# Self-attention with queries and keys projected transposed and regrouped by transfers, in a fused four-layer kernel

### Which function is being tuned?

```python
x = L0(x, ctx)    # causal cross-attention, layer norm, feed-forward
x = L1(x, ctx)    # scores * weights, masked; output projection, layer norm
x = L2(x, ctx)    # block-diagonal projections, feed-forward
# L3
xn = rms_norm(x, attn_norm_w)
q, k, v = split(xn @ to_qkv_w, 3)          # each [b, 16 heads, n, 64]
def rope(t):                               # neighbouring features form a pair
    z = t.reshape(t.shape[:-1] + (-1, 2))
    rh = stack([-z[..., 1], z[..., 0]], -1).reshape(t.shape)
    return t * cos + rh * sin
q, k = rope(q), rope(k)
kf = concatenate([k_extra, persist, k], 2) # 16 memory + 16 persistent + own keys
vf = concatenate([v_extra, persist, v], 2)
scores = einsum('bhid,bhjd->bhij', q, kf) * 64 ** -0.5
probs = softmax(where(mask, scores, -1e30))
x = x + merge_heads(einsum('bhij,bhjd->bhid', probs, vf)) @ to_out_w
x = x + (silu(g) * a) @ ff_w2 + ff_b2      # a, g from rms_norm(x) @ ff_w1 + ff_b1
```

### What was edited?

In A3 the columns of the q and k weights are permuted to even features, then odd features, in blocks of 128, and are now the stationary operand, so that q and k leave TensorE transposed. VectorE multiplies them by transposed cosine and sine tables, and GpSimd forms even and odd results by a subtraction and an addition. Sixteen transfers a batch from SBUF to SBUF then put the 64 features of each head together in qF and kF; the transposes of q and k and their copies out of PSUM are gone. The projections run two batches ahead instead of one, P's transposes come right after the scores, the persistent part of the output comes after the local one, and the values have two PSUM banks. Ahead of A2 and in F2 the tables, the memory keys and the weights are laid out for this; A2's loads no longer wait for the store of the memory values. In A1 ScalarE forms the block keys in four instructions straight from PSUM, where GpSimd did it from a copy in SBUF, and VectorE keeps the values earlier.

```diff
+            def block_keys(b):
+                act.wait_ge(k_made.sem(b), k_made.count(ph, b))
+                wait_earlier(act, s_made, ph, b, 2)
+                for h in range(QH):
+                    ins = nc.scalar.activation(kblk_s[b.par][:, h * C:(h + 1) * C], k_col_bank[:, K_COL:K_COL + C], ACT.Identity,
+                                               bias=key_bias_rows[:, h:h + 1], scale=rowmask[:, h:h + 1])
+                ins.then_inc(kblk_made.sem(b), 1)
...
                 if has(2):
-                    keep_k(b + 2)
+                    block_keys(b + 2) if weighted else keep_k(b + 2)
...
                     normalise(b + -1)
                 if has(1):
-                    mask(b + 1, 1)
+                    keep_v(b + 1)
                 if has(-2):
                     sums(b + -2)
                 if has(1):
-                    peak_masked(b + 1, 1)
+                    mask(b + 1, 1)
                 if has(-2):
                     statistics(b + -2)
                 if has(1):
-                    keep_v(b + 1)
+                    peak_masked(b + 1, 1)
                 if has(-2):
                     aggregate(b + -2)
...
-        q_bank, k_bank = bank[0:2]
-        k_turn, q_turn = bank[2:4]
+        rope_bank = bank[0:2]
+        p_bank, x_bank = bank[2], bank[2]
+        vo_banks = (bank[6], bank[3])
+        out3_bank = bank[7]
         s_view = two[:].rearrange("p (r n) -> p r n", n=512)[:, :, 0:HC * KEYS].rearrange("p r (c k) -> p r c k", k=KEYS)
-        vo_bank, out3_bank = bank[6], bank[7]
-        HALF = 2 * HC * KH
         P_COL, PM_COL = 128, 256
-        IN = {"q": q_bank, "k": k_bank}
+        BLOCKS, F = H // 4, KH // 2
+        QPERM = {"q": HD3, "k": 2 * HD3}
+        def key_place(c):
+            return c % 2 * BLOCKS + c // 2
         def self_sync(sp):
             def tokens(ap, b):
                 return at(ap, b).rearrange("b t d -> (b t) d")
+            def gather(b, what, eo):
+                done = q3_turned if what == "q" else k3_turned
+                sp.wait_ge(done.sem(b), done.count(ph3, b, eo))
+                src = turned[what][eo].rearrange("p (n t) -> p n t", t=T)
+                for h in range(4):
+                    rows = slice(h % 2 * KH + eo * F, h % 2 * KH + (eo + 1) * F)
+                    if what == "q":
+                        dst = qF[b.par][rows, :].rearrange("p (n c t) -> p n c t", c=2, t=T)[:, :, h // 2]
+                        sp.dma_start(dst, src[h * F:(h + 1) * F]).then_inc(qF_loaded.sem(b), 16)
+                    else:
+                        dst = kF[b.par][rows, :].rearrange("p (c n k) -> p c n k", c=2, k=KEYS)[:, h // 2, :, 0:SEG]
+                        sp.dma_start(dst, turned[what][eo].rearrange("p (n k) -> p n k", k=SEG)[h * F:(h + 1) * F]).then_inc(kF_loaded.sem(b), 16)
+            def gather_both(b, what):
+                for eo in range(2):
+                    gather(b, what, eo)
...
             def step(b, has):
-                if has(3):
-                    n = b + 3
...
                 if has(1):
-                    n = b + 1
...
+                    gather_both(b + 1, "k")
+                if has(4):
+                    load_x(b + 4)
+                if has(1):
+                    load_vom(b + 1)
+                    load_residual(b + 1)
                 if has(-1):
                     sp.wait_ge(out3_taken.sem(b + -1), out3_taken.count(ph3, b + -1, 1))
                     sp.dma_start(tokens(target[ph3], b + -1), y_s[(b + -1).par][:]).then_inc(y3_stored.sem(b + -1), 16)
+                if has(2):
+                    gather_both(b + 2, "q")
             return NB, step
...
-            def project(b, what, h):
-                col = "qk".index(what) * HD3 + h * HALF
-                if what == "q" and h == 0:
+            def project(b, what):
+                if what == "q":
                     pe.wait_ge(xnT_kept.sem(b), xnT_kept.count(ph3, b))
-                old, old_h = half_before(b, h)
-                if old.exists:
...
+                old, old_what = (b, "q") if what == "k" else (b + -1, "k")
+                for eo in range(2):
+                    if old.exists:
+                        pe.wait_ge(roped[old_what].sem(old), roped[old_what].count(ph3, old, eo))
+                    for n in range(BLOCKS):
+                        col = QPERM[what] + (eo * BLOCKS + n) * 128
+                        mm = nc.tensor.matmul(rope_bank[eo][:, n * T:(n + 1) * T], wqkv[:, col:col + 128], xnT_s[b.lap], start=True, stop=True)
+                    mm.then_inc(made[what].sem(b), 1)
             def scores(b, h):
-                pe.wait_ge(qT3_kept.sem(b), qT3_kept.count(ph3, b, h))
-                pe.wait_ge(kT3_kept.sem(b), kT3_kept.count(ph3, b, h))
-                pe.wait_ge(kmem_placed.sem(b), kmem_placed.count(ph3, b, h))
+                if h == 0:
+                    pe.wait_ge(qF_loaded.sem(b), qF_loaded.count(ph3, b))
+                    pe.wait_ge(kF_loaded.sem(b), kF_loaded.count(ph3, b))
+                    pe.wait_ge(kmem_placed.sem(b), kmem_placed.count(ph3, b))
                 old, old_h = half_before(b, h)
                 if old.exists:
                     pe.wait_ge(shifted3.sem(old), shifted3.count(ph3, old, old_h))
...
-                            first = (2 * c + g) * KEYS
+                            pair = h * HC + c
+                            tok, key = pair * T + g * SEG, (2 * key_place(pair) + g) * KEYS
                             mm = nc.tensor.matmul(bank[4 + r][g * SEG:(g + 1) * SEG, c * KEYS:(c + 1) * KEYS],
-                                                  qT_s3[h][rows, c * T + g * SEG:c * T + (g + 1) * SEG], kTx_s[h][rows, first:first + KEYS],
+                                                  qF[b.par][rows, tok:tok + SEG], kF[b.par][rows, key:key + KEYS],
                                                   start=False, stop=(c == HC - 1), skip_group_check=True)
                 mm.then_inc(s3_made.sem(b), 1)
...
                     last = Batch(GROUPS // 2 - 1, 1)
                     pe.wait_ge(ft_made.sem(last), ft_made.count("F2", last))
-                if g:
-                    pe.wait_ge(vo_kept.sem(b), vo_kept.count(ph3, b, 2 * h))
-                else:
-                    old, old_h = half_before(b, h)
-                    if old.exists:
-                        pe.wait_ge(vo_kept.sem(old), vo_kept.count(ph3, old, 2 * old_h + 1))
+                old, old_h = half_before(b, h)
+                if old.exists:
+                    pe.wait_ge(vo_kept.sem(old), vo_kept.count(ph3, old, 2 * old_h + g))
                 for r in range(2):
-                    mm = nc.tensor.matmul(vo_bank[r * SEG:(r + 1) * SEG, :], xnT_s[b.par][:, g * SEG:(g + 1) * SEG],
+                    mm = nc.tensor.matmul(vo_banks[g][r * SEG:(r + 1) * SEG, :], xnT_s[b.lap][:, g * SEG:(g + 1) * SEG],
                                           wvo[:, (2 * h + r) * HC * D:(2 * h + r + 1) * HC * D], start=True, stop=True)
...
                 if later:
-                    pe.wait_ge(kT3_kept.sem(later[0]), kT3_kept.count(ph3, *later))
+                    pe.wait_ge(xnT_kept.sem(later), xnT_kept.count(ph3, later))
                 for c in range(HC):
-                    mm = nc.tensor.transpose(k_turn[:, c * T:(c + 1) * T], pn_s[h][:, c * T:(c + 1) * T], ident[:])
+                    mm = nc.tensor.transpose(p_bank[:, c * T:(c + 1) * T], pn_s[h][:, c * T:(c + 1) * T], ident[:])
                 mm.then_inc(pT3_made.sem(b), 1)
                 old, old_h = half_before(b, h)
...
                     mm = nc.tensor.transpose(out3_bank[0:H, PM_COL:PM_COL + T], pm_s[b.par][:], ident[:])
                 mm.then_inc(pp3_made.sem(b), 1)
-            def attend_persistent(b, h):
-                pe.wait_ge(pp3_kept.sem(b), pp3_kept.count(ph3, b, h))
...
             def attend_local(b, h):
                 pe.wait_ge(pT3_kept.sem(b), pT3_kept.count(ph3, b, h))
                 pe.wait_ge(vo_kept.sem(b), vo_kept.count(ph3, b, 2 * h + 1))
+                pe.wait_ge(pp3_kept.sem(b), pp3_kept.count(ph3, b, h))
                 for c in range(HC):
                     for g in range(T // SEG):
-                        mm = nc.tensor.matmul(out3_bank[g * SEG:(g + 1) * SEG, 0:D], pT_s3[h][:, c * T + g * SEG:c * T + (g + 1) * SEG],
-                                              vo_s[h][:, (g * HC + c) * D:(g * HC + c + 1) * D],
-                                              start=False, stop=(c == HC - 1), skip_group_check=True)
-                mm.then_inc(out3_made.sem(b), 1)
+                        nc.tensor.matmul(out3_bank[g * SEG:(g + 1) * SEG, 0:D], pT_s3[h][:, c * T + g * SEG:c * T + (g + 1) * SEG],
+                                         vo_s[h][:, (g * HC + c) * D:(g * HC + c + 1) * D],
+                                         start=(c == 0), stop=False, skip_group_check=True)
+            def attend_persistent(b, h):
+                if h == 1:
```

(193 more changed lines are left out.)

103 lines of the change are left out of this document (43 added, 60 removed).

### Where does the old version spend its time?

How to read it: one execution, slowest core, us unless ns; L and a number is a source line. 1 busy time by engine, 2 the same in 40 slices (tenths; PEclk the granted TensorE clock), 3 DMA queues, 4 the chain that set the end, 5 groups by cost and what they waited for, 6 DMA issues and landing times. The chain is left out here.

```text
span 2743.7 us, 82027 instructions
## 1 busy us (share of the span) xinstructions
PE 2500.9 (91%) x26108; PEld 1758.8 (64%) x26108; DVE 1876.2 (68%) x4255; ACT 1588.2 (58%) x3469; POOL 1596.7 (58%) x2566
## 2 busy tenths in 40 slices
PE   7999999967777778999989899999999999999899
PEld 4666667955565556777768755555555555555587
DVE  5666661178888865777765667777777777777566
ACT  4777775556666655777764445555555555555433
POOL 2555553168888873555666755555555555555432
PEclk9999999989999998999999999999999999999999
DMA  4111112254544421221112200000000000000021
GB/s 116 38 38 38 38 36 60 66 152 146 149 142 143 149 84 37 46 46 46 46 41 68 63 12 15 12 15 12 14 13 12 15 12 14 13 12 14 18 59 54
DMA packets 229771, 144.42 MB, mean 53 GB/s; under 512 B 58864, under 2 KB 220657, under 8 KB 229489
## 3 DMA queue, kind: packets, MB, share of 16 engines
q1 hardware_dynamic: 229680, 143.27, 18.8%
HBM read 113.29 MB, written 29.88 MB: 52 GB/s over the span
## 5 line engine op out<-in xcount | busy, mean ns | idle before, releaser
L1632 POOL TENSOR_TENSOR sb_region<-sb_region 128x512 f32<-128x512 f32 x256 | 326.8, 1277 | 421.4 <-DVE sb_region L1559 420.0
L658 PE MATMUL bank<-sb_ident,sb_region 128*77 128x128 f32 x3072 | 414.4, 278 | 83.4 <-ACT sb_pT L746 83.4
L746 ACT ACTIVATE sb_pT<-bank 77x1024 f32<-77x1024 f32 x384 | 390.3, 1016 | 105.2 <-PE bank L658 105.2
L658 PEld LDWEIGHTS bank<-sb_ident,sb_region 128*77 128x77 f32 x3072 | 351.1, 151 | 136.9 <-issue 135.6
L842 DVE TENSOR_REDUCE sb_max<-bank 128x8 f32<-128x616 f32 x256 | 203.5, 795 | 207.1 <-PE bank L640 116.4
L1497 ACT ACTIVATE sb_region<-bank 128x512 f32<-128x512 f32 x256 | 153.0, 598 | 268.3 <-PE bank L1404 268.3
L741 ACT ACTIVATE sb_region<-sb_region 128x616 f32<-128x616 f32 x384 | 275.1, 716 | 8.5 <-POOL sb_region L979 6.2
L1404 PE MATMUL bank<-sb_wvo,sb_region 128*64 128x512 f32 x1024 | 275.6, 617 | 0.7 <-ACT sb_region L1497 0.7
L674 PE MATMUL bank<-sb_pT,sb_v 77*32 77x128 f32 x6144 | 247.8, 279 | 23.8 <-DVE sb_t L911 19.8
L1352 PE MATMUL bank<-sb_wqkv,sb_region 128*128 128x512 f32 x512 | 264.2, 599 | 0.4 <-ACT sb_region L1522 0.4
L674 PEld LDWEIGHTS bank<-sb_pT,sb_v 77*32 77x32 f32 x6144 | 145.7, 109 | 141.1 <-issue 92.3
(11 more groups left out here) (178 smaller groups left out, 5809.4 us busy)
## 6 DMA issues: line engine op xcount, KB each, us to landing
sb_region<-in_side SPq DMA_DIRECT2D x64, 616.0 KB, 3.8
scratch_after_A<-sb_y SPq DMA_DIRECT2D x256, 64.0 KB, 1.7
sb_fx<-scratch_after_A SPq DMA_DIRECT2D x96, 128.0 KB, 2.1
sb_mask<-in_mask SPq DMA_DIRECT2D x64, 154.0 KB, 2.3
sb_x<-scratch_after_F SPq DMA_DIRECT2D x128, 64.0 KB, 1.8
sb_ctx<-in_ctxT SPq DMA_DIRECT2D x192, 38.5 KB, 1.9
sb_x<-in_x SPq DMA_DIRECT2D x64, 64.0 KB, 1.8
sb_xr<-in_x SPq DMA_DIRECT2D x64, 64.0 KB, 1.8
```

What stands on the lines that cost most here:

```text
L658: mm = nc.tensor.transpose(two[0:C, h * T:(h + 1) * T], p_s[b.par][:, head * C:(head + 1) * C], ident[:])
L746: nc.scalar.activation(pT_s[k][:], two[0:C, :], ACT.Copy).then_inc(pT_kept.sem(b), 1)
L1632: nc.gpsimd.tensor_tensor(turned[what][h][:], ropeC[what][h][:], ropeS[what][h][:], ALU.add).then_inc(added.sem(b), 1)
```

### How long did it take before?

| | |
|---|---|
| time, median of 3 runs (lowest to highest) | 2749.97 us (2748.81 to 2752.29) |
| profiled execution: its time, its span | 2745.54 us, 2743.7 us |
| PE, TensorE matmul | 2500.9 us busy, 91% of the span |
| PEld, TensorE weight load | 1758.8 us, 64% |
| DVE, VectorE | 1876.2 us, 68% |
| ACT, ScalarE | 1588.2 us, 58% |
| POOL, GpSimd | 1596.7 us, 58% |
| DMA, share of 16 engines | 18.8% |

### What happened to the run time?

Change in run time: -5.3%.

The changed kernel takes 2604.31 us (median of 3 runs, 2601.15 to 2606.06) against 2749.97 us. The ratio is 0.9468 with a 95% interval of 0.945 to 0.9487: it is 5.3% faster. The profiled execution has a span of 2599.3 us, 144.4 us less than before.

The account below looks back on a forecast made before the run. The prediction took the self-attention stage (A3) to be bound by TensorE. Its terms: 2750 - 130 (transposes) + 5 (projections) + 10 (waits) + 10 (pipeline, tables) - 5 (cross stages) = 2640 us, 2595 to 2705 in 8 cases of 10.

Parts of the forecast that it names:

- TensorE's sum: TensorE's work in A3: 2.04 us a batch less for transposes, 130 us in all; projections 5 us more in all.
- The allowances: Added time: 10 us for new waits, and 10 us for the longer pipeline and the permuted weights and angles.
- new waits in the softmax chain: In A3, softmax chain over VectorE, ScalarE and GpSimd estimated at 6 us against a half of 6.8; 10 us allowed.
- Filling and draining the longer pipeline: The longer pipeline of A3, together with the permuted weights and angles, was put at 10 us more.
- the term that was mis-sized: Moves in the cross stages, ahead of A3, were put at 5 us less.
- VectorE did not drop: In A3, two sine multiplications of 415 ns become one of about 690; VectorE falls from some 11.5 to 10.9 us a batch.
- The transfers: In A3, 1 MB more a batch takes 4 us, perhaps 8 in pieces of 256 bytes, within a batch.
- The danger named in the forecast: In A3, 16 transfers through one queue take say 17 us a batch, TensorE waits, kernel about 2840 us; slower 0.11.

### Why the prediction held, and where its steps missed

The forecast was 2640 us, with a range of 2595 to 2705, and 2604.31 us was measured. The gain was 146 us where 110 was expected. Of the 36 us between them 22 are the stages before A3, 10 are waits that did not come, and the rest is small.

**The main cause.** In A3 TensorE was busy 849 of 850 us before and 749.93 of 750 us after, so a microsecond of its work is a microsecond of time. The stretch before:

```profile
1650.00:2500.00 850.00, 849.04 (x8611) 502.38 (x8613) 638.90 (x1360) 438.30 (x982) 490.89 (x708) 1.00 0.05 13
```

The change took 16 transposes of q and k from each of 64 batches, 2.04 us a batch. A3 lost 120.6 us, and TensorE's busy time in it 123.9. With eight transposes put back into every half of a batch, and nothing else, the kernel took 2712.9 us, 109 of the 146 us lost again.

**TensorE's sum.** It was forecast as -2.04 us for the transposes and +0.08 us for the projections as 16 small matmuls. From scores to scores, away from the ends of A3, a batch took 15.61 us before and 13.61 after, a step of 2.00 us, or 128 us in 64 batches. The projections cost +0.14 us (1.79 us a half against 2 x 0.86). Two terms were not seen and cancelled: P's transposes now come right behind the scores and take 0.59 us a half and not 0.44, +0.30 us a batch; and shorter joints elsewhere (the transpose of x 0.26 to 0.11 us, the first mask matmuls of a batch's half 0.33 to 0.22, the values 1.91 to 1.87) give about as much back. That the sum came out within 0.04 us a batch is thus in part luck. The 0.15 us of P's transposes is the price of the first transposes behind the scores, since with eight others put ahead of them these took 1.02 us and P's were back at 0.44. So the 16 transposes of q and k were worth 2 x 0.87 us a batch, 111 us, and not the 130 us of the forecast.

**The allowances.** Ten microseconds for new waits in the softmax chain were not needed, as TensorE had none between the ends of A3. Filling and draining the longer pipeline cost 7.4 us (A3 less 64 batches at the times above: 17.7 us before, 25.1 after), within the 10 put down for it and for the permuted tables.

**The stages before A3: the term that was mis-sized.** A gain of 5 us was put down for them and 27 came. In A1, VectorE's new order brings the copy of the values and the sums of an earlier batch ahead of the second mask, and ScalarE forms the block keys; A1 took 425.6 us in place of 440.8. With the block keys left on GpSimd, and VectorE's new order alone, A1 took 427.7 us and the kernel 2603.58. So the new order gave some 13 of the 15 us, and the block keys' move nothing that can be told from chance. In a stretch of 360 us before, TensorE had waited 30.9 us for the copy and 18.9 us for the sums. Both waits went, but others ahead of the scores grew from 2.8 to 45.9 us, so which of the two moves gave the gain stays open. With the block keys on ScalarE the new order is needed, though: with VectorE's old order the kernel took 2679.97 us, at a granted clock of 0.92 in place of 1.00 in the same stretch, and why it is that much was not isolated. In F2, 5.0 us came mostly from a store of the memory values that the loads no longer wait for. The chain of waits before had it:

```profile
1440.38 4.25 DMA scratch_vomem<-sb_vomem
```

A2 gave 6 to 7 us, for which no cause was isolated.

**VectorE did not drop.** It was to fall from 11.5 to 10.9 us a batch, as two multiplications by the sine became one, and stayed at 11.7 (638.9 us busy in 850 before, 642.5 in 750 after). The step took two multiplications by the sine as 2 x 415 ns, but those are latencies that overlap: before, a pair took 0.75 us of time, and the one in its place takes 0.68, so four a batch give 0.3 us and not 0.6. The sum of squares, once a batch, took more than that back: its mean went from 555 to 1014 ns. It cost nothing, as VectorE was not the limit.

**The transfers: right in bytes, wrong in the resource.** The forecast had the DMA engines busy for 4 us a batch, perhaps 8, and the rise of the share from 0.05 to 0.38 is 4.5 us of 13.6. But what runs out first is SyncE's time to issue. The changed kernel's timeline of SyncE's queue, over one batch:

```profile
2006.69 5.22 SPq L1343 DMA_DIRECT2D sb_kF<-sb_region  x8
2012.31 0.34 SPq L1364 DMA_DIRECT2D sb_x<-scratch_after_F  x1
2012.95 0.34 SPq L1352 DMA_DIRECT2D sb_vom<-scratch_vomem  x1
2013.55 0.34 SPq L1357 DMA_DIRECT2D sb_xb<-scratch_after_F  x1
2014.10 0.36 SPq L1376 DMA_DIRECT2D scratch_after_A<-sb_y  x1
2014.71 5.17 SPq L1340 DMA_DIRECT2D sb_pT<-sb_region  x8
```

The 16 transfers hold it for 10.4 us, and with the other four at 2.3 us (what they and the gaps between them take where the queue has no rest) it is taken for about 12.7 of 13.6 us. The danger named in the forecast, that the transfers take 17 us a batch and the kernel 2840 us, did not come. But the room was under 1 us a batch by this estimate, and not the 5 us or more that the bytes would have left. With every one of the 16 issued twice the kernel took 3241 us at a DMA share of 0.40; with the same bytes and pieces once more in two transfers it took 2782 us at a share of 0.60. The Trainium skill, "Perfetto Trace Analysis", section "What 'DMA-bound' means", reads a solid row of DMA slices on the issuing engine's sequencer track as the generation of descriptors and not the movement of data. The trace agrees in so far as that, with every transfer issued twice, SyncE's row was solid at 0.65 us a transfer while the DMA engines were 40% busy.

### What carries over to other kernels?

Where one engine is busy all the time, take the change of its work from the chain of waits, which has what instructions take together, and not from their means. Price transfers twice, as bytes on the DMA engines and as issues on the engine that issues them; here 16 of 64 KB filled SyncE for 10.4 us of 13.6 us while the DMA engines were busy for 5. And test parts of a change in pairs as well as alone: the block keys' move was worth nothing that could be measured, but it made the new order on VectorE indispensable.

### What was not expected of the hardware?

**The price of a transfer's issue depends on its shape.** A load of 64 KB in 128 rows holds SyncE for 0.34 us. One of the regrouping transfers, also 64 KB, from 32 partitions to 32, holds it for 0.60 us, in pieces of 512 bytes (q) as of 256 (k, twice as many). A transfer of 512 KB over 128 partitions in 1024 or 2048 pieces holds it for 0.65 us. So the cost does not follow the bytes. What it follows was not isolated.

**VectorE's sum of squares stretched.** It reads x twice from SBUF. All its durations in A3 (ns, minimum, median, maximum), of the kernel before and the changed one:

```profile
L1587 DVE CUSTOM_DVE_ANT_0 sb_region<-sb_x x51: 331/423/1029, 1712.3 to 2492.3; 128x128 f32<-128x128 f32 x51
```

```profile
L1581 DVE CUSTOM_DVE_ANT_0 sb_region<-sb_x x51: 943/1079/1090, 1706.2 to 2386.6; 128x128 f32<-128x128 f32 x51
```

In both kernels a GpSimd instruction that reads SBUF is under way whenever it begins; what changed is how much of that one is left. Before, it mostly began in the last 0.3 us of the addition (L1632). In the changed kernel it always begins 0.33 to 0.48 us after the start of the subtraction (L1629, 1.27 us). An instance of each of the changed kernel, VectorE's and GpSimd's (start us, us):

```profile
2005.49 1.08 DVE L1581 CUSTOM_DVE_ANT_0 sb_region<-sb_x 128x128 f32<-128x128 f32 x1
```

```profile
2005.15 1.27 POOL L1629 TENSOR_TENSOR sb_region<-sb_region 128x512 f32<-128x512 f32 x1
```

The subtraction ends at 2006.42 us and the sum of squares, which began 0.34 us after it, at 2006.57 us, 0.15 us later. So it is for each of the 51 sums of squares in either view: it ends 0.15 us after the GpSimd instruction that was under way when it began, whether that one had run for 0.17 us by then or for 1.09. The Trainium skill, "SBUF — State Buffer", section "Who interferes with whom", says that a VectorE instruction with two inputs in SBUF contends with a GpSimd instruction that reads SBUF, and that the one issued first keeps the other blocked. By that rule, the sum of squares waits for GpSimd's instruction to end, and the trace agrees with the 0.15 us above. No run here moved the sum of squares away from GpSimd's instructions.
